# An adapter, layer norm and mixture-of-experts kernel rebuilt: adapter and shared network interleaved in 512-row tiles, expert weights resident

**Profiler page.** How to read it: one execution, slowest core, us unless ns; L and a number is a source line. 1 busy time by engine, 2 the same in 40 slices (tenths; PEclk the granted TensorE clock), 3 DMA queues, 4 the chain that set the end, 5 groups by cost and what they waited for, 6 DMA issues and landing times.

```text
span 807.0 us, 16381 instructions
## 1 busy us (share of the span) xinstructions
PE 706.4 (88%) x5800; PEld 621.0 (77%) x5800; DVE 550.9 (68%) x1294; ACT 358.1 (44%) x619; POOL 349.1 (43%) x278
## 2 busy tenths in 40 slices
PE   1638495852999999999999999999999999999995
PEld 0427374742888888888899999988999989999984
DVE  2678979786688788756666666666666666666662
ACT  1332232331777788744343444433444433344430
POOL 2143535411788880000544444544444544454454
PEclk9855555557899999999999999999999999999998
DMA  8868736030589995293888898889988989977750
GB/s 290 296 199 267 263 98 236 19 105 7 166 280 294 292 313 219 107 313 121 256 246 255 255 251 250 261 231 269 265 253 236 269 257 247 261 246 235 234 184 7
DMA packets 79763, 178.58 MB, mean 221 GB/s; under 512 B 15938, under 2 KB 56642, under 8 KB 67266
## 3 DMA queue, kind: packets, MB, share of 16 engines
q1 hardware_dynamic: 63490, 154.52, 58.7%
q0 software_dynamic: 14304, 16.93, 10.3%
q10 hardware_dynamic: 1888, 6.09, 2.0%
HBM read 135.56 MB, written 43.77 MB: 222 GB/s over the span
## 4 chain that ended last, share of the span: by engine, by line
PE 72%; DVE 4%; DMA 3%; issue 2%; ACT 1%; POOL 0%; POOLq 0%; ACTq 0%; DVEq 0%; SPq 0%
PE H L1031 34%; PE Y L1062 34%; DMA out_y<-ereg,xl 2%; PE T L1049 2%; DMA xl<-xs_sorted 1%; PE H L992 1%; POOL out_y L469 0%; PE Y L971 0%; PE T L954 0%; PE T L982 0%; ACT hl L542 0%; DVE wreg L803 0%; POOLq L60 0%; PE H L962 0%; DVE wreg L714 0%
## 5 line engine op out<-in xcount | busy, mean ns | idle before, releaser
L579 ACT ACTIVATE hf<-H,prm_t 128x256 f32<-128x256 f32 x312 | 159.3, 561 | 241.4 <-PE H L1031 241.4
L1031 PE MATMUL H<-ereg,wreg 128*128 128x256 f16 x1872 | 210.7, 273 | 1.6 <-DVE ereg L885 1.6
L1062 PE MATMUL Y<-wreg,hh 128*128 128x256 f16 x1248 | 206.4, 273 | 0.0
L1031 PEld LDWEIGHTS H<-ereg,wreg 128*128 128x128 f16 x1872 | 183.1, 98 | 23.0 <-DVE ereg L885 1.8
L469 POOL DMA_INDIRECT out_y<-ereg,xl x78 | 126.2, 1618 | 115.7 <-DVE ereg L900 92.0
L1062 PE MATMUL Y<-wreg,hl 128*128 128x256 f16 x624 | 170.1, 273 | 0.0
L461 POOL TENSOR_SCALAR xl<-ereg,wsel 128x256 f32<-128x256 f32 x78 | 72.5, 934 | 185.4 <-DVE wsel L915 176.3
L1062 PEld LDWEIGHTS Y<-wreg,hh 128*128 128x128 f16 x1248 | 122.1, 98 | 13.7
L878 DVE TENSOR_SCALAR hh<-hf,prm_t 128x512 f16<-128x512 f32 x156 | 76.9, 493 | 66.9 <-ACT hf L579 63.6
L880 DVE SCALAR_TENSOR_TENSOR hl<-hf,prm_t,hh 128x512 f16<-128x512 f32 x156 | 117.3, 752 | 5.6
L452 POOL DMA_INDIRECT xs_sorted<-xl,pos x64 | 84.1, 1314 | 42.7 <-DVE pos L852 23.5
(11 more groups left out here) (166 smaller groups left out, 830.1 us busy)
## 6 DMA issues: line engine op xcount, KB each, us to landing
wreg<-w_split SPq DMA_DIRECT2D x78, 1024.0 KB, 6.7
w_split<-wreg SPq DMA_DIRECT2D x13, 1024.0 KB, 10.0
xl<-xs_sorted SPq DMA_DIRECT2D x39, 260.0 KB, 4.5
ereg<-in_w SPq DMA_DIRECT2D x8, 1024.0 KB, 6.4
stage<-in_w SPq DMA_DIRECT2D x8, 1024.0 KB, 6.8
wreg<-in_vecs SPq DMA_DIRECT2D x16, 384.0 KB, 4.8
ereg<-in_b SPq DMA_DIRECT2D x39, 128.0 KB, 5.5
wreg<-in_wpack SPq DMA_DIRECT2D x16, 256.5 KB, 5.3
```

Of the source, the lines that this page charges most:

```text
L579: act.activation(hf[:, c, half * 256:(half + 1) * 256], H[c][:, half * 256:(half + 1) * 256], ACT.Gelu_apprx_tanh, bias=pr[:, ch:ch + 1], ...
L1031: t = pe.matmul(H[c][:, half * 256:(half + 1) * 256], W[0][h][:, q * 1024 + col:q * 1024 + col + P], v[:, q * 256:(q + 1) * 256], start=i ...
L1062: t = pe.matmul(Y[k % 2][:, j * D:(j + 1) * D], hx[:, k % 2, ch * 256 + j * P:ch * 256 + (j + 1) * P], W[1][h][:, ch * D:(ch + 1) * D], st ...
```

**Starting point.**

- timed runs: 809.18, 818.28, 821.92 us
- profiled span: 807.0 us (the page gives no other time for that execution)
- TensorE matmuls busy: 706.4 us, 88% of the span
- VectorE, ScalarE, GpSimd busy: 550.9, 358.1, 349.1 us
- chain: expert and shared products: 34% (first), 34% (second)
- last product of the chain ends at: 791.77 us
- weight loads in the routed stage: 78 of 1024 KB, 6.7 us each to landing

**Task.**

```python
# x: (16, 256, 256); one adapter id per batch
z = relu(x @ Wd[ids] + bd[ids])                    # 256 -> 128
y = x + z @ Wu[ids] + bu[ids]                      # 128 -> 256
xl = layernorm(y) * g[ids] + b[ids]
p = softmax(xl @ gate_w + gate_b)                  # 8 experts
v, i = top_k(p, 2); v = v / (sum(v) + 1e-9)
mlp = lambda t, w1, b1, w2, b2: gelu(t @ w1 + b1) @ w2 + b2    # 256 -> 1024 -> 256
out = x + xl + mlp(xl, shared) + sum(v[k] * mlp(xl, expert i[k]) for k in 0, 1)
```

**Change tried.** Nearly the whole program is written anew. Batches go in pairs through adapter and norm, each part of that work at a fixed step offset from the pair's own start, one pair every 3.5 steps; the shared network runs in eight tiles of 512 rows in the same steps, from step 0 to 31. A step holds two eighths of a tile's first product (6 matmuls of 512 columns each), a quarter of the previous tile's second product (24 matmuls of 256 columns), and after both the small products of the pairs under way. The rows are split into fp16 halves before they are turned, and DMA transposes turn them, in both stages. Each pair's rows are scattered into a region of fixed size per expert while later pairs are normalised. All split expert weights stay on the chip in `wreg`; the store to DRAM and the loads per tile are gone, and a routed tile's products read `wreg` at an offset held in a register. Two of the 16 expert weight units are prepared in the first stage, 14 during the routed tiles. The diff is cut to the new order of the work; lines are shifted left.

```diff
-        xs_d = nc.dram_tensor("xs_sorted", (SLOTS, RW), F32, kind="Internal").ap()
-        ws_d = nc.dram_tensor("w_split", (NE, 2, P, 2 * 2048), F16, kind="Internal").ap()
-        prm_d = nc.dram_tensor("prm", (NE, P, 16), F32, kind="Internal").ap()
...
+        xs_d = nc.dram_tensor("xs_rows", (ROWS, RH // 2), I32, kind="Internal").ap()
+
+        wreg = sb("wreg", [P, NE * 4096], F32)
...
+def base(p):
+
+    return 7 * p // 2 + FIRST
+
+def at(s, o):
+
+    return [p for p in range(NP) if s - base(p) == o]
...
+    def turn_rows(p):
+        sp.wait_ge(v_xl, p + 1)
+        if p >= 3:
+            sp.wait_ge(p_h, 8 * (p - 2))
+            sp.wait_ge(p_lg, p - 2)
+        for i in range(4):
+            sp.dma_start_transpose(xT16_of(p)[:, :, i * P:(i + 1) * P], xr[:, p % 3, i, 0:2 * D]).then_inc(d_tr[p % 3], 16)
...
+    def load_rows(n):
+        if n == 0:
+            scattered(sp)
+            sp.wait_ge(d_pad, 16 * (NE + 1))
+        if n < 3:
+            sp.wait_ge(p_h, 8 * (NP - 1))
+            sp.wait_ge(p_lg, NP - 1)
+        else:
+            sp.wait_ge(pe_h, 4 * (n - 2))
+        r = sp.value_load(etab[0:1, NX + n:NX + n + 1], min_val=0, max_val=ROWS - TS)
+        sp.dma_start_transpose(xTe_of(n), xs_d[bass.ds(r, TS), 0:D].bitcast(F16)).then_inc(d_xe[n % 3], 16)
+        if n >= 6:
+            sp.wait_ge(d_add, 32 * (n - 5))
+        sp.dma_start(xgm[:, n % 6, :, :], xs_d[bass.ds(r, TS), D:RH // 2].bitcast(F32).rearrange("(j p) d -> p j d", p=P)).then_inc(d_me[n % 6], 16)
+        if n >= 3:
+            sp.wait_ge(q_b2, 3 * (n - 2))
+        e = sp.value_load(etab[0:1, n:n + 1], min_val=0, max_val=NE - 1)
+        sp.dma_start(b2t[:, n % 3, :], b2[bass.ds(e, 1), :].broadcast_to([P, D])).then_inc(d_b2[n % 3], 16)
...
+    def scatter(p, i):
+        pool.wait_ge(v_pos, p + 1)
+        pool.wait_ge(v_meta, p + 1)
+        pool.wait_ge(v_xl, p + 1)
+        pool.wait_ge(q_tok, p + 1)
+        for q in range(2):
+            pool.indirect_dma_start(xs_d, bass.IndirectOffsetOnAxis(pos[:, p % 3, i, q:q + 1], 0), xr[:, p % 3, i, :].bitcast(I32), None).then_inc(d_row[p % 3], 16)
...
+    for s in range(FIRST, NS):
+        for p in at(s, 11):
+            scatter(p, 2)
+            scatter(p, 3)
+        for p in at(s, 3):
+            root(p)
+        for p in at(s, 5):
+            rows(2 * p)
+            rows(2 * p + 1)
+        for p in at(s, 0):
+            xb(2 * p)
+        for p in at(s, 1):
+            xb(2 * p + 1)
+        for p in at(s, 6):
+            residual(2 * p)
+            residual(2 * p + 1)
+            tokens(p)
+        for p in at(s, 10):
+            scatter(p, 0)
+            scatter(p, 1)
+
+    def weigh_bias(n):
...
+    def high_rows(p):
+        act.wait_ge(q_xn, 2 * p + 2)
+        act.wait_ge(v_xs, 1)
+        if p >= 3:
+            act.wait_ge(d_row[p % 3], 16 * 8 * (p // 3))
+            act.wait_ge(d_tr[p % 3], 16 * 4 * (p // 3))
+        act.activation(xr[:, p % 3, :, 0:D], yb[:, p % 2, :, :].rearrange("p b (j d) -> p (b j) d", j=2), ACT.Copy, scale=XS).then_inc(a_xh, 1)
...
+    def gelu(t, c):
+        g = 8 * t + c
+        pr = prm[:, NE, :]
+        act.wait_ge(p_h, g + 1)
+        act.wait_ge(v_scale, 1)
+        if g >= 4:
+            act.wait_ge(v_lo, (g - 4) // 2 + 1)
+        act.activation(hf[:, g % 4, :], H[g % 3][:, :], ACT.Gelu_apprx_tanh, bias=pr[:, c:c + 1], scale=pr[:, 8:9]).then_inc(a_g, 1)
+    def high_h(t, q):
+        pr = prm[:, NE, :]
+        g = 8 * t + 2 * q
+        act.wait_ge(a_g, g + 2)
+        if t >= 2:
+            act.wait_ge(p_y, 2 * (t - 1))
+        act.activation(hh[:, t % 2, q * 1024:(q + 1) * 1024], hf[:, g % 4:g % 4 + 2, :].rearrange("p a n -> p (a n)"), ACT.Copy, scale=pr[:, 9:10]).then_inc(a_hh, 1)
...
+    def low_rows(p):
+        dve.wait_ge(a_xh, p + 1)
+        dve.scalar_tensor_tensor(xr[:, p % 3, :, D:2 * D], yb[:, p % 2, :, :].rearrange("p b (j d) -> p (b j) d", j=2), XS,
+                                 xr[:, p % 3, :, 0:D], ALU.mult, ALU.subtract).then_inc(v_xl, 1)
...
+    def low_h(t, q):
+        pr = prm[:, NE, :]
+        g = 8 * t + 2 * q
+        dve.wait_ge(a_hh, 4 * t + q + 1)
+        if t >= 2:
+            dve.wait_ge(p_y, 2 * (t - 1))
+        dve.scalar_tensor_tensor(hl[:, t % 2, q * 1024:(q + 1) * 1024], hf[:, g % 4:g % 4 + 2, :].rearrange("p a n -> p (a n)"), pr[:, 9:10],
+                                 hh[:, t % 2, q * 1024:(q + 1) * 1024], ALU.mult, ALU.subtract).then_inc(v_lo, 1)
+    def shared_rows(b):
+        pr = prm[:, NE, :]
+        dve.wait_ge(p_y, b + 1)
+        dve.wait_ge(q_acc, b + 1)
+        a = acc_of(b).rearrange("p j d -> p (j d)")
+        dve.scalar_tensor_tensor(a, Y[b % 2][:, :], pr[:, 10:11], a, ALU.mult, ALU.add).then_inc(v_acc, 1)
+    for s in range(FIRST, NS):
+        t, q = s // 4, s % 4
+        if s >= 6 and s % 2 == 0:
+            shared_rows((s - 6) // 2)
+        for p in at(s, 6):
+            low_rows(p)
+        for p in at(s, 4):
+            roots(p)
+        for p in at(s, 5):
+            gain(2 * p)
+            gain(2 * p + 1)
+        for p in at(s, 10):
+            place(p)
+            weigh(p)
+        for p in at(s, 8):
+            choose(p)
+        for p in at(s, 2):
+            statistics(2 * p)
+        for p in at(s, 3):
+            variances(p, statistics(2 * p + 1))
+        if s == 28:
+            tables()
+        if s == -1:
+            gate_halves()
+            constants()
+        for u in early(s, 4 if s < 4 else 3):
+            unit_low(u)
+        for u in early(s, 2):
+            unit_scale(u)
+        if s >= 0:
+            low_h(t, q)
+
+    def split_h(n, c):
+        pr = prme[:, n % 3, :]
+        dst = slice(c * 512, (c + 1) * 512)
+        if n >= 2:
+            dve.wait_ge(pe_y, n - 1)
...
+    def split_h(n, c):
+        pr = prme[:, n % 3, :]
+        dst = slice(c * 512, (c + 1) * 512)
+        if n >= 2:
+            dve.wait_ge(pe_y, n - 1)
+        else:
+            dve.wait_ge(p_y, B - 2 + 2 * n)
+        dve.wait_ge(ae_g, 8 * n + 2 * c + 2)
+        dve.tensor_scalar(hh[:, n % 2, dst], hf[:, c, :], pr[:, 9:10], None, ALU.mult).then_inc(v_own, 1)
+        dve.wait_ge(v_own, next(own))
+        dve.scalar_tensor_tensor(hl[:, n % 2, dst], hf[:, c, :], pr[:, 9:10], hh[:, n % 2, dst],
+                                 ALU.mult, ALU.subtract).then_inc(ve_lo, 1)
...
+    def gemm1(t, c):
+        g = 8 * t + c
+        if c == 0:
+            pe.wait_ge(d_tr[t % 3], 16 * 4 * (t // 3 + 1))
+            if t == 0:
+                pe.wait_ge(v_low, 1)
+        if g >= 3:
+            pe.wait_ge(a_g, g - 2)
+        xp = xT16_of(t)
+        for n, (k, h, a) in enumerate((k, h, a) for k in range(2) for h, a in ((0, 0), (0, 2), (1, 0))):
+            m = pe.matmul(H[g % 3][:, :], wsh[:, 0, h, k * 1024 + c * P:k * 1024 + c * P + P], xp[:, a + k, :], start=n == 0, stop=n == 5)
+        m.then_inc(p_h, 1)
...
+    def gemm2(t, j):
+        pe.wait_ge(v_lo, 4 * t + 4)
+        b = 2 * t + j // 2
+        if j % 2 == 0 and b >= 2:
+            pe.wait_ge(v_acc, b - 1)
+        if t == 0 and j == 0:
+            pe.wait_ge(v_low, 2)
+        for c in range(8):
+            for n, (hx, h) in enumerate(((hh, 0), (hh, 1), (hl, 0))):
+                m = pe.matmul(Y[b % 2][:, j % 2 * D:(j % 2 + 1) * D], hx[:, t % 2, c * 512 + j * P:c * 512 + (j + 1) * P],
+                              wsh[:, 1, h, c * D:(c + 1) * D], start=c == 0 and n == 0, stop=c == 7 and n == 2)
+        if j % 2:
+            m.then_inc(p_y, 1)
...
+    for s in range(FIRST, NS):
+        t, q = s // 4, s % 4
+        if s >= 0:
+            gemm1(t, 2 * q)
+            gemm1(t, 2 * q + 1)
+        if s >= 4:
+            gemm2(t - 1, q)
+        for p in at(s, 9):
+            rank(p)
+        for p in at(s, 7):
+            logits(p)
+        for p in at(s, 1):
+            up(2 * p)
+            down(2 * p + 1)
+        for p in at(s, 2):
+            up(2 * p + 1)
+        for p in at(s, 0):
+            down(2 * p)
+        for u in early(s, 1 if s < 4 else 2):
+            unit_bound(u)
+        if s == 28:
+            total()
...
+    def expert_gemm1(n, e):
+        pe.wait_ge(d_xe[n % 3], 16 * (n // 3 + 1))
+        xp = xTe_of(n)
+        for c in range(4):
+            if n:
+                pe.wait_ge(ae_g, 8 * (n - 1) + 2 * c + 2)
+            else:
+                pe.wait_ge(a_g, 8 * NP)
+            for half in range(2):
+                col = (2 * c + half) * P
+                for i, (k, h, a) in enumerate((k, h, a) for k in range(2) for h, a in ((0, 0), (0, 2), (1, 0))):
+                    m = pe.matmul(H[c][:, half * 256:(half + 1) * 256], we[:, bass.ds(e + h * 2048 + k * 1024 + col, P)],
+                                  xp[:, a + k, :], start=i == 0, stop=i == 5)
+            m.then_inc(pe_h, 1)
+            for u in late(n, c, 4):
+                unit_bound(u)
...
+    def expert_gemm2(n, e):
```

(97 more changed lines are left out.)

1215 lines of the change are left out of this document (490 added, 725 removed).

**Outcome.** The kernel now needs 12.5% less time.

The kernel after takes 710.54 us (median of four runs, 709.5 to 714.56), the kernel before 820.1 us (median of four, 809.18 to 822.1). The ratio is 0.8755, 95% interval [0.8675, 0.8835]: 12.5% less time. The ratio is taken over the fast executions alone, and some of those of the kernel before were slower, which is why it is not that of the two medians. The forecast was 710 us.

The account below looks back on a forecast made before the run. TensorE was taken to set the end: about 50 us of start, 224 us of steps, 409 us of routed tiles and 15 us after the last product make 698 us, plus 11 us to the timed median: 710 us, range 680 to 762.

Parts of the forecast that it names:

- the engine that sets the end: TensorE, busy for 209.37 of 210 us at full clock from 390 to 600 us in the kernel before.
- 32 steps: Shared products with adapter, gate and rank products beside them: 7.0 us expected a step, 224 us.
- the main effect: First stage: the adapter, alone until about 177 us before, runs beside the shared products, 32 steps of 5.24 plus about 1.4 us.
- The transposes of the routed stage: Routed tiles: transposes leave TensorE, saving 39 x 0.44 = 17 us.
- The weight loads: Weight store and 78 weight loads removed; none is waited for by the chain, so worth nothing.
- until the first shared product: Start of the kernel: about 50 us until the first pair of batches is normalised and turned.
- 39 routed tiles: Routed stage: 39 x 10.48 = 409 us, tiles without their transposes.
- behind the last product: End of the kernel: 15 us after the last product, as in the kernel before.
- from the span to the timed median: The timed median lies 11 us above the profiled span, taking 698 us to 710 us.
- three engines with loads close together: Per step: TensorE 5.24 plus about 1.4 us, GpSimd 5.4, VectorE some 5.8; hence 7.0 us expected.
- The quarter ahead of the small products: Steps: second product's quarter placed first keeps TensorE off the small products' waits; size taken as inside the 7.0 us.
- The way to the other side: Routed products: unhidden register work, 40 ns on each of 3,744, 150 us, about 860 us; slower by over 2% 0.04.

Follow-up runs that it names:

- the fastest version of the kernel: Kernel after with scatters moved to steps 12 and 13 of a pair and routing weights from a tanh, not an exponential: 682.86 us, ratio 0.8421 to the kernel before.

**Why the prediction was right, and which terms were off.**

The forecast was 710 us and the kernel took 710.5. The direction, the place of the gain and the engine that sets the end were right. That the sum came out within 1 us was luck: its terms were off by 2 to 20 us, in both directions.

**What bounds the kernel.** TensorE was named as the engine that sets the end, and it is: after the change it works 422.3 of the last 423 us before its last product and 198 of the 233 us of the 32 steps in which adapter and shared network run side by side.

**The main cause: the adapter beside the shared network.** This was called the main effect. Before, adapter, norm and gate ran alone until 177 us, at a TensorE clock of 0.50 (the lower of its two levels, 1.2 of 2.4 GHz) for most of it; then came 26 us around the routing, in which TensorE was busy for 11, and 167 us of shared products. After, all of this ends at 283.2 us in place of 370.7. These 87.5 us are nearly nine tenths of the 99.2 us by which the span fell. The two traces divide them: 29.9 us are idle time of TensorE that is gone, and 57.6 us are busy time. Of the busy time, 21 us come from the adapter's products, the same in number and shape but run at a mean clock of 0.92 where it had been 0.50 for most of the stage; 20 us from gate products in fp16 halves (7.9 in place of 27.9 us); and 17.6 us from 64 transposes of this stage, which the forecast, with its transposes of the routed stage alone, did not name. So running side by side gave the idle time and, as the clock was higher beside the shared products, probably the 21 us; some 38 of the 87.5 us are due to the other two changes. This is worked out from the traces of two kernels that differ in nearly everything; no run made these changes one by one.

**The transposes of the routed stage.** They were given 39 x 0.44 = 17 us. The routed stage became 14.2 us shorter. The 17 us are there, since nothing but the two products of 5.24 us is left of a tile; what is missing is the bound products of the 14 weight units prepared beside the routed tiles, 14 x 0.22 = 3.1 us, which the sum had not counted.

**The weight loads.** They were called worth nothing. That was tested: with the loads of 37 of 39 tiles left out of the kernel before, its span was 804.4 in place of 807.0 us and a routed tile still 10.92 us.

**The terms of the sum.**

| term | forecast | measured |
|---|---|---|
| until the first shared product | 50 us | 39.1 us |
| 32 steps | 32 x 7.0 = 224 us | 233.6 us (7.3 a step) |
| second product of the last shared tile, behind the steps | inside the steps | 10.5 us |
| 39 routed tiles | 409 us | 412.1 us |
| behind the last product | 15 us | 12.5 us |
| from the span to the timed median | 11 us | 2.7 us |

The first and the last term were too large by 10.9 and 8.3 us, the one behind the last product by 2.5. Steps and last shared product were too small by 20.1 us, 10.5 of which are a matter of place: all the shared work was put inside the 32 steps, but the first four have no second product, so four quarters come behind the last step. Two of the terms rest on misreadings of the kernel before. "15 us after the last product as now" was read from the chain, whose last product is TensorE's last but one; from the real last one it was 10.0 us. And the 11 us from span to median were the distance from the span of one execution to the median of three: a single execution's time lies about 2 us above its own span.

**Why a step takes 7.3 us.** The forecast put the size of a step down to three engines with loads close together: TensorE 6.6, VectorE 5.8, GpSimd 5.4 us (its own figures for GpSimd give 5.3). For TensorE this was close: with the 10.5 us that came behind the steps it is (198.25 + 10.5) / 32 = 6.5 us, and 6.2 without. The others were lower, 159.5 / 32 = 5.0 and 128.1 / 32 = 4.0 us of busy time. What made a step longer than TensorE's 6.2 us was 1.1 us of waiting, and its largest cause was not a load but an order. With the same scatters put two steps later, GpSimd was as busy as before (132.9 us for 128.1), a step took (252.9 - 39.7) / 32 = 6.7 us, and the kernel 690.8 us, 19.7 us less. The eight scatters of a pair of batches had stood ahead of the bias addition of the next pair, for which VectorE waited up to 7.6 us, and TensorE for VectorE. Cutting the residual addition to 4 of 256 columns gave 8.9 us; taking ScalarE's 16 table loads away gave 0.7 us, which can't be told from nothing, while the scatters stood in the way, and together with six small VectorE operations a pair 7.9 us after they were moved.

**The quarter ahead of the small products.** That a quarter of the second product stands ahead of a step's small products was taken as inside the 7.0 us. Its worth is small: with the quarter behind them the kernel took 713.5 us, 3 us more by the medians, with ranges that overlap; the gate product waited 10.3 us for the transposed rows in place of 3.3. In the fastest version of the kernel it was worth 1 us, which can't be told from nothing.

**The way to the other side.** The danger named was that register work for the weight offsets would not hide behind the matmuls. It hides, at 48 offset instructions for 96 matmuls: a product takes 5.24 us with fixed and with computed addresses. But it hides narrowly. With 80 offset instructions a tile the kernel took 769.2 us, which is 1.53 us more a tile for 32 instructions of 46 ns, so the forecast's figure of 40 ns was near what an offset instruction costs once it no longer hides; with three more register loads a tile it took 785.8 us, and with 88 offset instructions and the three loads 886.9 us, slower than the kernel before. (At 10 ns for each of the 3,744 matmuls the forecast's sum would be 747 us and not 745.) A chance of 0.04 for that side was not earned by anything in the profile of before, which had no register work on TensorE at all.

**What to carry to other kernels.**

Where engines wait for each other and each works off its own queue in order, look at what stands ahead of the operation that another engine waits for, before moving work to another engine: the same eight scatters a pair, two steps later, made the kernel 20 us faster. A change that brings nothing may be worth something once another limit is gone, so try it again on the better kernel. To say where an engine's work ends, take its own last instruction: the chain of waits can leave TensorE before its last product. When a matmul takes its address from a register, count offset instructions and register loads per matmul, let products share offsets, and load the register values as few times as possible.

**What the runs showed that was not expected.**

**Register work on TensorE has a sharp edge.** From 48 to 80 offset instructions for 96 matmuls, the two products of a tile went from 5.24 us each to 5.90 and 6.11 us, at an unchanged clock. An offset instruction takes 46 ns and a matmul 109 ns; up to one for every second matmul nothing of it showed, and of the 32 more nearly all did. Three more register loads a tile made stops of 1.3 to 2.0 us ahead of the first product, in which no other engine was waited for. Behind one of 1.95 us the granted clock fell to 0.55 for the first 3.3 us of the product, which took 7.08 in place of 5.41 us.

**VectorE stands still beside GpSimd's additions.** In the kernel after, VectorE's split of 1,024 columns of normalised rows, from two SBUF inputs, takes 1.28 us in the median and took 3.52 us at 166.56 us, beside GpSimd additions that ran until 169.0 us. In the kernel with the scatters two steps later the same line takes 1.28 us all eight times, but a small operation is hit, once in eight (its median is 0.17 us): the timeline of VectorE in that kernel has

```profile
147.57 5.03 DVE L743 TENSOR_TENSOR wreg<-wreg 128x32 f32<-128x32 f32 x1
```

while GpSimd's shows additions without a gap over the same time:

```profile
147.62 1.27 POOL L381 TENSOR_TENSOR wreg<-wreg 128x512 f32<-128x512 f32 x1
148.84 2.48 POOL L391 TENSOR_TENSOR wreg<-wreg 128x512 f32<-128x512 f32 x2
151.28 1.26 POOL L381 TENSOR_TENSOR wreg<-wreg 128x512 f32<-128x512 f32 x1
```

An operation on 32 columns takes 5.03 us, and four additions of 5.01 us in all run side by side with it. The Trainium skill, on the page "SBUF — State Buffer" in the section "Who interferes with whom", says that a VectorE instruction with two SBUF inputs contends with a GpSimd instruction that reads SBUF. The trace agrees: both kinds of instruction are of that form here, and the two times match. That VectorE got no turn between the four additions is what the trace adds. No run took the additions away. The slow splits of the routed stage, up to 1,858 ns for 752, fit the same cause, but that was not tested; they cost nothing there, since TensorE did not wait for them.

**A tanh rides in the GELU's table, an exponential does not.** The exponential of the routing weights brought 16 of the kernel's 18 table loads, of 1.28 us each; with the tanh two are left.
